# Two low parts per chunk made by accumulating DMAs, and one more layer-2 pair split, in a fused DLRM tower

## Chip, cores and metric

One core of one Trainium2 chip. The metric is device time in microseconds. In the trace, PE is TensorE, DVE is VectorE, ACT is ScalarE, POOL is GpSimd and SP is SyncE.

## What is computed

A batch of 2048 rows, 39 embedding gathers of 16 floats each, a three-layer compressed interaction network (CIN), and a small MLP on its output.

```python
e = jnp.stack([tbl_f[ids[:, f]] for f in range(39)], axis=1)     # (2048, 39, 16)
x0 = xk = e
for W, b in ((w0, b0), (w1, b1), (w2, b2)):                       # CIN
    z = relu(einsum('bhd,bkd,hks->bsd', x0, xk, W) + b[None, :, None])
    xk, direct = z[:, :64], z[:, 64:]                             # last layer: all of z is direct
logit = sum(concatenate(directs, axis=1), axis=-1)                # (2048, 256)
y = relu(relu(concat(logit, dense_ctx) @ W_top1 + b1) @ W_top2 + b2) @ W_top3
```

## The kernel before

The work goes in 64 chunks. A chunk is 128 batch rows by 4 of the 16 embedding lanes, so 512 columns; four chunks (`q` = 0 to 3) make one step `t` of 128 rows. Each layer of a chunk is a list of items. For layers 1 and 2 an item is a **pair**: DVE multiplies replicated input rows (`x0rep`) by the maps of the layer below into a 128 x 1024 product, and PE contracts its two 128 x 512 halves with two weight tiles into a PSUM sum `ps_z`.

A pair has one of three kinds (`KINDS1`, `KINDS2`, ten pairs each).

- **WHOLE**: PE multiplies the fp32 product by fp32 weights (L852).
- **V**: the product stands in PSUM (`ps_v`). ACT rounds it to `hi` (fp32r, L746), DVE makes `lo = product - hi` (L347, L349, L350), and PE makes three fp32r passes: `w_lo x hi` and `w_hi x hi` (L894), `w_hi x lo` (L868).
- **G**: the same, but the product stands in `prod` (SBUF) and POOL makes `lo` (L347).

Pair 4 of each layer (`STACKED`) needs one matmul less. The order of a chunk's items is written out by hand: the ten pairs of layer 1, then pairs 7, 8, 9 of layer 2 of the chunk *before* among the four layer-0 items of the chunk *after* (`MID = "TT0T000"`), then pairs 0 to 6 of layer 2 (the head). All engines walk this one list:

```python
ITEMS = LAYER1 + MIDDLE + HEAD
```

Layer 2's head starts on `maps2`, which ACT makes from layer 1's sum (L734) as soon as PE has contracted the last pair of layer 1. Layer 1 of the next chunk starts on `maps1`, which ACT makes after head pair 5 and which needs the layer-0 items. PE holds a pair's low pass back by one item: it contracts the high part of item k, then the high part of item k+1, then the low part of item k (`held`, `low_passes`).

Buffers are rings shared by all chunks: `prod` has 8 slots, `hi` 6 and `lo` 4. PE's `s_used` frees `hi` and `lo`. ACT also copies the transposed rows (`x0stack`, L728), issues their store (L362) and the load of the rotations (L381), and rectifies the direct halves (L739). POOL also issues the 39 indirect gathers of the step after next, one or two behind each of its low parts (L486), and sums the lanes before its eighth low part of a chunk (`lane_sums`, L499 to L519). SP issues the loads of `x0rep`, three to a pair, each pair's as soon as its product has been made (L405).

Of the kernel before, what the change touches and what calls it, by code (L numbers as in the profile page):

```python
# [41 lines left out]
Q = D // LANES  # L42
# [38 lines left out]
ALU = mybir.AluOpType  # L81
ACT = mybir.ActivationFunctionType
# [3 lines left out]

WHOLE, V, G = "whole", "V", "G"
KINDS1 = [V, G, WHOLE, G, V, G, WHOLE, G, V, WHOLE]  # L90
KINDS2 = [V, G, WHOLE, G, V, WHOLE, G, G, V, G]
MID = "TT0T000"
HEAD2 = I1 - MID.count("T")
LAYER1 = [(1, j, kind) for j, kind in enumerate(KINDS1)]
# [10 lines left out]
def count(items, kinds):  # L105
    return sum(kind in kinds for _, _, kind in items)


NI = len(ITEMS)
NS = count(ITEMS, (V, G))  # L110
STORED = (WHOLE, G)
NP = count(ITEMS, STORED)
WHOLE1, WHOLE2 = ([j for _, j, kind in layer if kind == WHOLE] for layer in (LAYER1, LAYER2))
SPLIT1, SPLIT2 = ([j for _, j, kind in layer if kind != WHOLE] for layer in (LAYER1, LAYER2))
ALL = (WHOLE, V, G)

assert KINDS1[STACKED] != WHOLE and KINDS2[STACKED] != WHOLE
assert Q % 2 == 0 and NP * Q % PRODS == 0 and NS * Q % HIS == 0 and NS * Q % LOS == 0 and len(TAIL) == 3
assert 2 * H1 <= len(SPLIT1) * 2 * S and M1 * H2 <= len(SPLIT2) * 2 * S


# [49 lines left out]

def rows_of(j):
# [7 lines left out]
def dlrm_tower(nc, tables, ids, dense_t, ident, w0a, w0b, w1_whole, w2_whole, w_split, cin_bias, wt1, wt1d, bt1,  # L180
               wt2, bt2, wt3, x0rows, logits, out):
    with ExitStack() as ctx:
# [6 lines left out]
        def sem(name):  # L189
            return ctx.enter_context(nc.semaphore(name))  # L190
# [120 lines left out]

        def wait_lo(eng, c, k):

            kind = items_of(c)[k][2]
            eng.wait_ge(s_lov if kind == V else s_log, upto(c, k, (kind,)))

        def wait_split_free(eng, c, k, buffers):

            past = back(c, k, buffers, (V, G))
            if past:  # L320
                eng.wait_ge(s_used, upto(*past))

        def slot_of(q, c, k, kinds, buffers):

            own = count(items_of(c)[:k], kinds)
            if isinstance(c, int) and c < 0:
                return own
            return (before(c if isinstance(c, int) and c == 0 else Q + q, kinds) + own) % buffers

        def split_slot(q, c, k, buffers):  # L330

            return slot_of(q, c, k, (V, G), buffers)

        def product_of(q, c, k):

            if items_of(c)[k][2] == V:
                return ps_v[:, :, :]
            return prod[:, slot_of(q, c, k, STORED, PRODS), :, :]

        def make_lo(eng, op, c, q, k, done):  # L340

            eng.wait_ge(s_hi, upto(c, k, (V, G)))
            wait_split_free(eng, c, k, LOS)
            low, high = lo[:, split_slot(q, c, k, LOS), :, :], hi[:, split_slot(q, c, k, HIS), :, :]
# [137 lines left out]
        def _(pool):  # L482
# [7 lines left out]
            def lane_sums(t, q):  # L490
# [16 lines left out]
                if q == Q - 1:  # L507
# [4 lines left out]
                    else:  # L512
# [6 lines left out]
                    pool.tensor_tensor(into[:, 1, :], kept_half[:, 0:P], kept_half[:, P:half], ALU.add) \  # L519
                        .then_inc(s_add, 1)  # L520

            def step(t, q, tile=None, i=None):

                c = Q * t + q
                items = items_of(c)
                mine = [k for k, (_, _, kind) in enumerate(items) if kind == G]

                start, summed = GATHER_PLACE if q == 2 else 0, SUM_PLACE
                fields = list(QUARTERS[i]) if tile is not None else []
                for n, k in enumerate(mine):  # L530
                    if n == summed and (not isinstance(c, int) or c > 0):
                        lane_sums(*((t, q - 1) if q else (t - 1, Q - 1)))
                    if n == start and fields:
                        pool.wait_ge(s_ids[i], 16 * (tile + 1))
                        pool.nop(nofuse=True)
                        pool.wait_ge(s_spread, ROT * tile)
                        pool.nop(nofuse=True)
                    make_lo(pool, pool.tensor_tensor, c, q, k, s_log)
                    if n >= start and fields:
                        take = -(-len(fields) // (len(mine) - n))  # L540
                        gather(i, fields[:take])
                        fields = fields[take:]
                assert not fields
# [21 lines left out]

        @block.vector
        def _(dve):
            def wait_prod_free(c, k):

                if items_of(c)[k][2] == V:  # L570
                    past = back(c, k, 1, (V,))
                    if past:
                        wait_lo(dve, *past)
                    return
                past = back(c, k, PRODS, STORED)
                if past is None:
# [25 lines left out]
            def product(c, q, k):  # L602

                layer, j, _ = items_of(c)[k]
                out = product_of(q, c, k)
                wait_prod_free(c, k)
                if layer == 0:
                    rotate(c + 1, j, out)
                    return
                chunk, parity, maps, made = c, q % 2, maps1, s_maps1  # L610
                if layer == 2:
                    maps, made = maps2, s_maps2
                    if j >= HEAD2 and k < at(c, 2, 0):
# [89 lines left out]
        def _(act):  # L703
# [38 lines left out]
            def round_hi(c, q, k):  # L742

                act.wait_ge(s_prod, upto(c, k))
                wait_split_free(act, c, k, HIS)
                nc.scalar.activation(hi[:, split_slot(q, c, k, HIS), :, :], product_of(q, c, k),  # L746
                                     ACT.Copy).then_inc(s_hi, 1)

            def step(t, q):
                c = Q * t + q  # L750
# [40 lines left out]
            for q in range(Q):  # L791
# [1 line left out]
            end = CHUNKS - 1  # L793
            act.wait_ge(s_dense, 32)
            act.wait_ge(s_used, upto(end, max(k for k, item in enumerate(items_of(end)) if item[2] != WHOLE
                                              and split_slot(Q - 1, end, k, HIS) < 3)))
# [41 lines left out]
        def _(pe):  # L838
# [35 lines left out]
            def contract(c, q, k, counted=True):  # L874
# [10 lines left out]
                if kind == WHOLE:  # L885
# [4 lines left out]
                hi_slot, row = split_slot(q, c, k, HIS), split_row(layer, j)  # L890
                pe.wait_ge(s_hi, upto(c, k, (V, G)))
# [171 lines left out]
```

## Time and profile before

| | |
|---|---|
| median of 3 runs | 2460.04 us (2459.7 to 2463.76) |
| the profiled execution | 2457.64 us, span 2455.8 us |
| PE busy | 2352.2 us, 96% |
| DVE busy | 2258.8 us, 92% |
| POOL busy | 2089.4 us, 85% |
| ACT busy | 1377.8 us, 56% |
| DMA | 466.71 MB, 190 GB/s over the span |

The shares are over the whole span, in which the first 100 us are a ramp and the last 150 us hold the MLP. Between 100 and 2300 us PE is busy for 2181.53 of 2200 us, DVE for 2134.91 and POOL for 1956.99. The span less its two ends is 62 nearly equal chunks. The granted clock is 0.99 to 1.00 in that stretch.

### The profile page before, as it was taken

How to read it: one execution, taken by the hardware profiler on the slowest of the kernel's cores; microseconds unless marked ns; L12 is line 12 of the kernel's file. 1: busy time of each engine (PE TensorE's matmuls, PEld its weight loads, DVE VectorE, ACT ScalarE, POOL GpSimd, SP SyncE). 2: the span in 40 equal slices, each digit the busy share in tenths (PEclk: the TensorE clock that was granted, in tenths of full speed). 3: DMA queues.
4: the chain of work that ended last, by engine and by line, in shares of the span. 5: the costliest groups of instructions: out<-in, count | busy, mean ns of one | idle time of the engine just before them, and what ended most of it. 6: DMA issues, size and time to landing. Idle time of an engine off the chain costs nothing.

```text
span 2455.8 us, 35439 instructions
## 1 busy us (share of the span) xinstructions
PE 2352.2 (96%) x8280; PEld 1537.5 (63%) x8280; DVE 2258.8 (92%) x2137; ACT 1377.8 (56%) x1520; POOL 2089.4 (85%) x1364
## 2 busy tenths in 40 slices
PE   0799999999999999999999999999999999999989
PEld 0366666666666666666666666666666666666656
DVE  0599999999999999999999999999999999999982
ACT  1355555656555565655556565555656555565555
POOL 7689899898999989899998989999898999976660
PEclk9999999999999999999999999999999999999999
DMA  2767667766776776666676667667666666766640
GB/s 67 210 194 208 195 192 203 202 196 203 206 196 191 207 203 197 205 208 193 193 210 199 197 205 207 195 191 209 199 199 204 204 193 194 210 198 196 202 123 0
DMA packets 166936, 466.71 MB, mean 190 GB/s; under 512 B 53483, under 2 KB 67947, under 8 KB 159258
## 3 DMA queue, kind: packets, MB, share of 16 engines
q1 hardware_dynamic: 133850, 349.03, 50.9%
q10 hardware_dynamic: 13020, 111.62, 11.6%
q0 software_dynamic: 19968, 5.15, 2.4%
q14 instruction: 85, 0.70, 0.1%
q8 instruction: 13, 0.21, 0.0%
HBM read 455.78 MB, written 9.84 MB: 190 GB/s over the span
## 4 chain that ended last, share of the span: by engine, by line
PE 79%; POOL 10%; issue 6%; DVE 1%; ACT 1%; DMA 1%; SPq 1%; POOLq 0%; DVEq 0%; ACTq 0%
PE ps_z L852 32%; PE ps_z L894 27%; PE ps_z L868 16%; POOL lo L347 5%; POOL emb L486 4%; PE ps_x L844 1%; SPq L405 1%; DMA x0rep<-x0rows 1%; ACT hi L746 1%; PE ps_z L984 0%; DVE ps_v L618 0%; ACT direct L739 0%; PE ps_z L949 0%; PE ps_z L948 0%; PE ps_z L947 0%
## 5 line engine op out<-in xcount | busy, mean ns | idle before, releaser
L347 POOL TENSOR_TENSOR lo<-prod,hi 128x1024 fp32r<-128x1024 f32 x576 | 1382.2, 2400 | 169.9 <-ACT hi L746 117.8
L618 DVE TENSOR_TENSOR prod<-x0rep,maps 128x1024 f32<-128x1024 f32 x896 | 1063.6, 1215 | 16.4 <-DMA x0rep<-x0rows 11.7
L852 PE MATMUL ps_z<-prod,w_sb 128*128 128x512 f32 (+1 forms) x2176 | 1011.5, 594 | 12.4 <-DVE prod L598 12.4
L746 ACT ACTIVATE hi<-prod 128x1024 fp32r<-128x1024 f32 x576 | 610.3, 1060 | 465.5 <-DVE prod L618 441.6
L894 PE MATMUL ps_z<-hi,w_lo 128*128 128x512 f32 x1792 | 765.2, 427 | 12.0 <-ACT hi L746 6.3
L868 PE MATMUL ps_z<-lo,w_hi 128*128 128x512 f32 x1792 | 693.6, 468 | 18.8 <-POOL lo L347 17.0
L894 PE MATMUL ps_z<-hi,w_hi 128*128 128x512 f32 x1792 | 709.7, 396 | 0.0
L486 POOL DMA_INDIRECT emb<-tbl,ids_sb x624 | 598.8, 960 | 123.7 <-issue 101.8
L852 PEld LDWEIGHTS ps_z<-prod,w_sb 128*128 128x128 f32 (+1 forms) x2176 | 412.6, 190 | 364.2 <-issue 306.1
L746 ACT ACTIVATE hi<-ps_v 128x1024 fp32r<-128x1024 f32 x384 | 392.8, 1023 | 225.7 <-DVE ps_v L618 213.7
L618 DVE TENSOR_TENSOR ps_v<-x0rep,maps 128x1024 f32<-128x1024 f32 x384 | 470.6, 1225 | 52.8 <-issue 27.0
L868 PEld LDWEIGHTS ps_z<-lo,w_hi 128*128 128x128 f32 x1792 | 335.1, 189 | 222.8 <-issue 130.3
L894 PEld LDWEIGHTS ps_z<-hi,w_lo 128*128 128x128 f32 x1792 | 338.0, 189 | 118.0 <-issue 23.2
L894 PEld LDWEIGHTS ps_z<-hi,w_hi 128*128 128x128 f32 x1792 | 338.2, 189 | 101.5 <-issue 29.1
L347 DVE TENSOR_TENSOR lo<-ps_v,hi 128x1024 fp32r<-128x1024 f32 x256 | 311.8, 1218 | 1.2 <-ACT hi L746 1.2
L598 DVE TENSOR_TENSOR prod<-ps_x,x0rot 117x1024 f32<-117x1024 f32 (+1 forms) x256 | 266.4, 1082 | 18.4 <-DMA x0rot<-x0rows 18.4
L734 ACT ACTIVATE maps<-ps_z,cb_sb 64x512 f32<-64x512 f32 x256 | 166.8, 651 | 188.0 <-PE ps_z L852 183.3
L739 ACT ACTIVATE direct<-ps_z,cb_sb 64x512 f32<-64x512 f32 x128 | 87.4, 683 | 110.9 <-DVE prod L618 86.7
L349 DVE TENSOR_TENSOR lo<-ps_v,hi 128x512 fp32r<-128x512 f32 x128 | 88.0, 687 | 4.5 <-issue 4.4
L844 PE MATMUL ps_x<-ident_sb,emb_rot 128*117 128x128 f32 x256 | 38.9, 275 | 54.6 <-ACT emb_rot L719 54.6
L350 DVE TENSOR_TENSOR hi<-ps_v,hi 64x512 fp32r<-64x512 f32 x128 | 88.9, 694 | 1.7
L844 PEld LDWEIGHTS ps_x<-ident_sb,emb_rot 128*117 128x117 f32 x256 | 37.2, 182 | 61.8 <-issue 55.6
(70 smaller groups left out, 604.3 us busy)
## 6 DMA issues: line engine op xcount, KB each, us to landing
x0rep<-x0rows SPq DMA_DIRECT2D x640, 256.0 KB, 4.3
x0rep<-x0rows SPq DMA_DIRECT2D x1280, 128.0 KB, 4.4
x0rot<-x0rows ACTq DMA_DIRECT2D x62, 1638.0 KB
emb<-tbl,ids_sb POOLq DMA_INDIRECT x624
x0rows<-x0stack ACTq DMA_DIRECT2D x62, 78.0 KB
x0rows<-x0stack ACTq DMA_DIRECT2D x62, 42.0 KB
x0rep<-w_split SPq DMA_DIRECT2D x1, 1920.0 KB, 7.7
logits<-logit SPq DMA_DIRECT2D x15, 128.0 KB
```

What stands on the lines that cost most here:

```text
L347: op(low, product, high.bitcast(F32), ALU.subtract).then_inc(done, 1)
L349: op(low[:, 0, :], product[:, 0, :], high[:, 0, :].bitcast(F32), ALU.subtract)
L350: op(high[HALF:, 1, :], product[HALF:, 1, :], high[HALF:, 1, :].bitcast(F32), ALU.subtract) \
L486: pool.indirect_dma_start(emb[:, f, :], None, tables[f][:, :], bass.IndirectOffsetOnAxis(ap=ids_sb[:, f:f + 1], axis=0)).then_inc(s_gather ...
L598: nc.vector.tensor_tensor(out[0:ROWS0, 0:tiles, :], ps_x[0:ROWS0, None, :].broadcast_to([ROWS0, tiles, CHUNK]), x0rot[0:ROWS0, 2 * j:2 * j ...
L618: nc.vector.tensor_tensor(out, pair(parity, j), twice(maps), ALU.mult) \
L734: nc.scalar.activation(maps[half:half + HALF, :], z[rows:rows + HALF, :], ACT.Relu, bias=cb_sb[rows:rows + HALF, layer:layer + 1]).then_in ...
L746: nc.scalar.activation(hi[:, split_slot(q, c, k, HIS), :, :], product_of(q, c, k), ACT.Copy).then_inc(s_hi, 1)
L844: last = nc.tensor.transpose(ps_x[0:ROWS0, P * d:P * (d + 1)], emb_rot[:, LANES * q + d, :], ident_sb[:, :])
L852: last = nc.tensor.matmul(z[:, :], w[0:rows, tile, :], x[0:rows, i, :], start=first and i == 0, stop=final and i == len(tiles) - 1)
L868: last = nc.tensor.matmul(z[:, :], w, x, start=False, stop=j == I1 - 1 and i == len(passes) - 1)
L894: nc.tensor.matmul(z[:, :], w[:, row, i, :], hi[:, hi_slot, i, :], start=j == 0 and i == 0 and w is w_lo, stop=False)
```

## The change

A fourth kind, **A**, replaces G in pairs 1 and 3 of layer 2, and pair 2 of layer 2, which was WHOLE, becomes G. For a pair of kind A the product stands in `prod`, ACT rounds it to `hi` as before and then writes the product a second time, negated and rounded, into the `lo` slot; POOL issues one DMA that adds the fp32 product onto that slot, so `lo = product - hi`. Its completion has a semaphore of its own per pair, on which PE waits before the low pass and DVE before it reuses the product's slot.

A chunk now has 16 split pairs instead of 15, so the ring of six `hi` slots no longer closes after a step of four chunks (64 turns). The new class `Ring` goes round 11 times, twice with one slot fewer.

```diff
-WHOLE, V, G = "whole", "V", "G"
+WHOLE, V, G, A = "whole", "V", "G", "A"
+SPLIT = (V, G, A)
 KINDS1 = [V, G, WHOLE, G, V, G, WHOLE, G, V, WHOLE]
-KINDS2 = [V, G, WHOLE, G, V, WHOLE, G, G, V, G]
+KINDS2 = [V, A, G, A, V, WHOLE, G, G, V, G]
...
+class Ring:
+
+    def __init__(self, kinds, buffers):
+        self.kinds, self.turns = kinds, count(ITEMS, kinds) * Q
+        rounds = -(-self.turns // buffers)
+        short = rounds * buffers - self.turns
+        self.slots = [i for n in range(rounds)
+                      for i in range(buffers - ((n + 1) * short // rounds - n * short // rounds))]
...
         def wait_lo(eng, c, k):
 
-            kind = items_of(c)[k][2]
+            _, j, kind = items_of(c)[k]
+            if kind == A:
+                eng.wait_ge(s_added[j], 16 * (c + 1))
+                return
             eng.wait_ge(s_lov if kind == V else s_log, upto(c, k, (kind,)))
...
+            def add_product(c, q, k):
+
+                pool.wait_ge(s_minus, upto(c, k, (A,)))
+                pool.nop(nofuse=True)
+                pool.dma_start(lo[:, LO_RING.slot(q, c, k), :, :].rearrange("p a n -> p (a n)").bitcast(F32),
+                               product_of(q, c, k).rearrange("p a n -> p (a n)"), accum_op=ALU.add) \
+                    .then_inc(s_added[items_of(c)[k][1]], 16)
...
-                mine = [k for k, (_, _, kind) in enumerate(items) if kind == G]
+                mine = [k for k, (_, _, kind) in enumerate(items) if kind in (G, A)]
...
-                    make_lo(pool, pool.tensor_tensor, c, q, k, s_log)
+                    if items[k][2] == A:
+                        add_product(c, q, k)
+                    else:
+                        make_lo(pool, pool.tensor_tensor, c, q, k, s_log)
...
             def round_hi(c, q, k):
 
                 act.wait_ge(s_prod, upto(c, k))
-                wait_split_free(act, c, k, HIS)
-                nc.scalar.activation(hi[:, split_slot(q, c, k, HIS), :, :], product_of(q, c, k),
+                wait_split_free(act, c, q, k, HI_RING)
+                nc.scalar.activation(hi[:, HI_RING.slot(q, c, k), :, :], product_of(q, c, k),
                                      ACT.Copy).then_inc(s_hi, 1)
+                if items_of(c)[k][2] == A:
+                    wait_split_free(act, c, q, k, LO_RING)
+                    nc.scalar.activation(lo[:, LO_RING.slot(q, c, k), :, :], product_of(q, c, k), ACT.Copy,
+                                         scale=-1.0).then_inc(s_minus, 1)
```

ACT's queue at the head of layer 2, before the change: from the two halves of `maps2` to those of `maps1`. The four `hi` are pairs 0, 1, 3 and 4 (line 746 is line 786 in the changed kernel, 728 is 768, 362 is 391, 739 is 779).

```order
L734 ACTIVATE maps<-ps_z,cb_sb 64x512 [waits s_used,s_prod]
L734 ACTIVATE maps<-ps_z,cb_sb 64x512
L746 ACTIVATE hi<-ps_v 128x1024 [waits s_used,s_prod]
L746 ACTIVATE hi<-prod 128x1024 [waits s_used,s_prod]
L728 ACTIVATE x0stack<-ps_x 117x512 [waits s_store,s_xt]
L362 DMA x0rows<-x0stack 39x512 [waits s_stack,s_prod]
L362 DMA x0rows<-x0stack 21x512
L739 ACTIVATE direct<-ps_z,cb_sb 64x512
L746 ACTIVATE hi<-prod 128x1024 [waits s_used,s_prod]
L746 ACTIVATE hi<-ps_v 128x1024 [waits s_used,s_prod]
L734 ACTIVATE maps<-ps_z,cb_sb 64x512 [waits s_used]
```

The same place with the change. Line 790 is the negated rounding.

```order
L786 ACTIVATE hi<-ps_v 128x1024 [waits s_used,s_prod]
L786 ACTIVATE hi<-prod 128x1024 [waits s_used,s_prod]
L790 ACTIVATE lo<-prod 128x1024 [waits s_used]
L768 ACTIVATE x0stack<-ps_x 117x512 [waits s_store,s_xt]
L391 DMA x0rows<-x0stack 39x512 [waits s_stack,s_prod]
L391 DMA x0rows<-x0stack 21x512
L786 ACTIVATE hi<-prod 128x1024 [waits s_used,s_prod]
L779 ACTIVATE direct<-ps_z,cb_sb 64x512
L786 ACTIVATE hi<-prod 128x1024 [waits s_used,s_prod]
L790 ACTIVATE lo<-prod 128x1024 [waits s_used]
L786 ACTIVATE hi<-ps_v 128x1024 [waits s_used,s_prod]
L774 ACTIVATE maps<-ps_z,cb_sb 64x512 [waits s_used]
```

Three ACTIVATE instructions of 128 x 1024 have come in between pair 0's rounding and `maps1`: two negated roundings and the `hi` of pair 2. POOL's queue at the same place of a chunk that sums lanes, before: pair 1's low part, a gather, the lane sums, pair 3's low part, a gather, pair 6's.

```order
L347 TENSOR_TENSOR lo<-prod,hi 128x1024 [waits s_used]
L486 DMA emb<-tbl,ids_sb 128x16
L494 REGISTER_ALU
L125 ISA [waits s_direct1,s_direct0]
L502 TENSOR_TENSOR lanesum<-lanesum,direct 128x256 [waits s_add]
L503 REGISTER_ALU
L504 TENSOR_TENSOR lanesum<-lanesum,direct 128x256 [waits s_add]
L505 REGISTER_ALU
L342 REGISTER_ALU [waits s_add]
L321 REGISTER_ALU [waits s_hi]
L347 TENSOR_TENSOR lo<-prod,hi 128x1024 [waits s_used]
L486 DMA emb<-tbl,ids_sb 128x16
```

With the change (line 376 is the subtraction, 515 the gather, 555 the new DMA):

```order
L555 DMA lo<-prod 128x1024 [waits s_minus]
L515 DMA emb<-tbl,ids_sb 128x16
L523 REGISTER_ALU
L127 ISA [waits s_direct1,s_direct0]
L531 TENSOR_TENSOR lanesum<-lanesum,direct 128x256 [waits s_add]
L532 REGISTER_ALU
L533 TENSOR_TENSOR lanesum<-lanesum,direct 128x256 [waits s_add]
...
L376 TENSOR_TENSOR lo<-prod,hi 128x1024 [waits s_used]
L515 DMA emb<-tbl,ids_sb 128x16
L553 REGISTER_ALU
L555 DMA lo<-prod 128x1024 [waits s_minus]
```

The DMA of pair 3 stands behind pair 2's subtraction and a gather, and waits for ACT's second negated rounding.

## Rows read from the trace of the kernel before

**Rows 1.** The page: busy time, share of the span and instructions of each engine.

```profile
PE 2352.2 (96%) x8280; PEld 1537.5 (63%) x8280; DVE 2258.8 (92%) x2137; ACT 1377.8 (56%) x1520; POOL 2089.4 (85%) x1364
```

**Rows 2.** Windows of three chunks (q = 0, 1, 2) and of 10 us.

```profile
core 0: us, PE busy (x) PEld busy (x) DVE busy (x) ACT busy (x) POOL busy (x), PEclk, DMA share, GB/s
1115.11:1151.48 36.37, 35.80 (x127) 23.34 (x127) 35.91 (x35) 20.04 (x22) 33.57 (x24) 1.00 0.66 202
1151.48:1187.00 35.52, 35.52 (x127) 23.40 (x127) 34.01 (x33) 23.51 (x25) 30.66 (x20) 1.00 0.68 197
1187.00:1222.50 35.50, 35.50 (x128) 23.36 (x127) 34.83 (x34) 20.03 (x22) 33.05 (x22) 1.00 0.67 203
1120.00:1130.00 10.00, 10.00 (x33) 5.89 (x32) 9.74 (x11) 7.04 (x10) 9.11 (x9) 1.00 0.91 265
```

**Rows 3.** The chain that ended last, in one chunk: start us, us, what.

```profile
1149.76 1.72 PE ps_z L852 x4
...
1157.81 4.29 PE ps_z L852 x10
1162.11 1.86 PE ps_z L894 x8
1163.97 0.47 PE ps_z L868 x2
...
1166.62 1.40 PE ps_z L894 x6
...
1187.00 1.86 PE ps_z L894 x8
```

**Rows 4.** Timeline of PE: start us, us, instruction, idle before it and releaser.

```profile
1148.57 1.20 PE L868 MATMUL ps_z<-lo,w_hi 128*128 128x512 f32 x4 [0.57 <-POOL lo L347]
```

**Rows 5.** Timeline of DVE: layer 1's and layer 2's pair 0.

```profile
1127.89 1.23 DVE L618 TENSOR_TENSOR ps_v<-x0rep,maps 128x1024 f32<-128x1024 f32 x1 [0.22 <-DVE hi L350]
...
1152.94 1.23 DVE L618 TENSOR_TENSOR ps_v<-x0rep,maps 128x1024 f32<-128x1024 f32 x1 [1.18 <-issue]
...
1164.26 1.23 DVE L618 TENSOR_TENSOR ps_v<-x0rep,maps 128x1024 f32<-128x1024 f32 x1 [0.21 <-DVE hi L350]
```

**Rows 6.** Timeline of ACT (ACTq: its DMA issues), head of layer 2.

```profile
1155.32 1.06 ACT L746 ACTIVATE hi<-prod 128x1024 fp32r<-128x1024 f32 x1
1156.45 0.60 ACT L728 ACTIVATE x0stack<-ps_x 117x512 f32<-117x512 f32 x1
1157.19 1.55 ACTq L362 DMA_DIRECT2D x0rows<-x0stack  x2
1158.78 0.68 ACT L739 ACTIVATE direct<-ps_z,cb_sb 64x512 f32<-64x512 f32 x1 [1.73 <-DVE prod L618]
1159.37 1.04 ACT L746 ACTIVATE hi<-prod 128x1024 fp32r<-128x1024 f32 x1
...
1162.14 1.32 ACT L734 ACTIVATE maps<-ps_z,cb_sb 64x512 f32<-64x512 f32 x2 [0.83 <-PE ps_z L852]
```

**Rows 7.** Timeline of POOL: a gather; lane sums in three chunks.

```profile
1123.69 0.74 POOL L502 TENSOR_TENSOR lanesum<-lanesum,direct 128x256 f32<-128x256 f32 x1
...
1127.14 2.39 POOL L347 TENSOR_TENSOR lo<-prod,hi 128x1024 fp32r<-128x1024 f32 x1
...
1155.70 0.95 POOL L486 DMA_INDIRECT emb<-tbl,ids_sb  x1 [0.16 <-issue]
...
1160.19 0.74 POOL L499 TENSOR_TENSOR lanesum<-direct 128x256 f32<-128x256 f32 x1
1161.25 2.39 POOL L347 TENSOR_TENSOR lo<-prod,hi 128x1024 fp32r<-128x1024 f32 x1 [0.32 <-PE ps_z L852]
...
1196.19 0.74 POOL L502 TENSOR_TENSOR lanesum<-lanesum,direct 128x256 f32<-128x256 f32 x1
...
1198.06 2.40 POOL L347 TENSOR_TENSOR lo<-prod,hi 128x1024 fp32r<-128x1024 f32 x1 [0.32 <-POOL lanesum L504]
```

**Rows 8.** Loads of x0rep on SP's queue (128 and 256 KB): issue ns, then landing.

```profile
L405 SPq DMA_DIRECT2D x0rep<-x0rows x1920: 308/495/2407, 63.5 to 2345.8; - x192
...
DMA to landing us min/median/max: 3.3/4.4/12.9
```

More of the change, by code:

```diff
@@ L109 @@
 NI = len(ITEMS)
-NS = count(ITEMS, (V, G))
-STORED = (WHOLE, G)
+NS = count(ITEMS, SPLIT)
+STORED = (WHOLE, G, A)
 NP = count(ITEMS, STORED)
@@ L114 @@
 SPLIT1, SPLIT2 = ([j for _, j, kind in layer if kind != WHOLE] for layer in (LAYER1, LAYER2))
-ALL = (WHOLE, V, G)
+ALL = (WHOLE, V, G, A)
+ADDED = [j for _, j, kind in LAYER2 if kind == A]
 assert KINDS1[STACKED] != WHOLE and KINDS2[STACKED] != WHOLE
-assert Q % 2 == 0 and NP * Q % PRODS == 0 and NS * Q % HIS == 0 and NS * Q % LOS == 0 and len(TAIL) == 3
+assert Q % 2 == 0 and len(TAIL) == 3
 assert 2 * H1 <= len(SPLIT1) * 2 * S and M1 * H2 <= len(SPLIT2) * 2 * S
@@ L169, in back, with turn, slot, user_before @@
         c, k = c - 1, len(items_of(c - 1))
+class Ring:
[5 more added lines that the diff above has]
+                      for i in range(buffers - ((n + 1) * short // rounds - n * short // rounds))]
+        assert len(self.slots) == self.turns and short <= rounds
+    def turn(self, q, c, k):
+        own = count(items_of(c)[:k], self.kinds)
+        if isinstance(c, int) and c < 0:
+            return own
+        return (before(c if isinstance(c, int) and c == 0 else Q + q, self.kinds) + own) % self.turns
+    def slot(self, q, c, k):
+        return self.slots[self.turn(q, c, k)]
+    def user_before(self, q, c, k):
+        turn, n = self.turn(q, c, k), 1
+        while self.slots[(turn - n) % self.turns] != self.slots[turn]:
+            n += 1
+        return back(c, k, n, self.kinds)
+PROD_RING = Ring(STORED, PRODS)
+HI_RING = Ring(SPLIT, HIS)
+LO_RING = Ring(SPLIT, LOS)
 def rows_of(j):
@@ L280, in dlrm_tower @@
         s_log = sem("s_log")
+        s_minus = sem("s_minus")
+        s_added = {j: sem(f"s_added{j}") for j in ADDED}
         s_used = sem("s_used")
@@ L312, in wait_lo, with wait_split_free @@
         def wait_lo(eng, c, k):
-            kind = items_of(c)[k][2]
+            _, j, kind = items_of(c)[k]
+            if kind == A:
+                eng.wait_ge(s_added[j], 16 * (c + 1))
+                return
             eng.wait_ge(s_lov if kind == V else s_log, upto(c, k, (kind,)))
-        def wait_split_free(eng, c, k, buffers):
-            past = back(c, k, buffers, (V, G))
+        def wait_split_free(eng, c, q, k, ring):
+            past = ring.user_before(q, c, k)
             if past:
                 eng.wait_ge(s_used, upto(*past))
[L323 to L332, printed above, removed]
         def product_of(q, c, k):
@@ L337, in product_of @@
                 return ps_v[:, :, :]
-            return prod[:, slot_of(q, c, k, STORED, PRODS), :, :]
+            return prod[:, PROD_RING.slot(q, c, k), :, :]
         def make_lo(eng, op, c, q, k, done):
-            eng.wait_ge(s_hi, upto(c, k, (V, G)))
-            wait_split_free(eng, c, k, LOS)
-            low, high = lo[:, split_slot(q, c, k, LOS), :, :], hi[:, split_slot(q, c, k, HIS), :, :]
+            eng.wait_ge(s_hi, upto(c, k, SPLIT))
+            wait_split_free(eng, c, q, k, LO_RING)
+            low, high = lo[:, LO_RING.slot(q, c, k), :, :], hi[:, HI_RING.slot(q, c, k), :, :]
             product = product_of(q, c, k)
@@ L567, in _, with wait_prod_free @@
         def _(dve):
-            def wait_prod_free(c, k):
+            def wait_prod_free(c, q, k):
                 if items_of(c)[k][2] == V:
@@ L574, in wait_prod_free @@
                     return
-                past = back(c, k, PRODS, STORED)
+                past = PROD_RING.user_before(q, c, k)
                 if past is None:
@@ L605, in product @@
                 out = product_of(q, c, k)
-                wait_prod_free(c, k)
+                wait_prod_free(c, q, k)
                 if layer == 0:
@@ L795, in _ @@
             act.wait_ge(s_used, upto(end, max(k for k, item in enumerate(items_of(end)) if item[2] != WHOLE
-                                              and split_slot(Q - 1, end, k, HIS) < 3)))
+                                              and HI_RING.slot(Q - 1, end, k) < 3)))
             nc.scalar.activation(dense_st, dense_in, ACT.Copy).then_inc(s_dense_hi, 1)
@@ L860, in low_passes @@
                 z, row = (ps_z0, ps_z1, ps_z2)[layer], split_row(layer, j)
-                lo_slot = split_slot(q, c, k, LOS)
+                lo_slot = LO_RING.slot(q, c, k)
                 wait_lo(pe, c, k)
@@ L864, in low_passes @@
                 if j == STACKED:
-                    stack = hi[:, split_slot(q, c, k, HIS), 1, :]
+                    stack = hi[:, HI_RING.slot(q, c, k), 1, :]
                     passes[1:] = [(w_lo[:, row, 1, :], stack), (w_hi[:, row, 1, :], stack)]
@@ L889, in contract @@
                     return
-                hi_slot, row = split_slot(q, c, k, HIS), split_row(layer, j)
-                pe.wait_ge(s_hi, upto(c, k, (V, G)))
+                hi_slot, row = HI_RING.slot(q, c, k), split_row(layer, j)
+                pe.wait_ge(s_hi, upto(c, k, SPLIT))
                 for i in range(1 if j == STACKED else 2):
```

## The prediction

> **What bounds the kernel now.** I read the page's busy shares first, then windows, then the chain, then the timelines of one chunk. The shares show PE fullest and DVE close behind [rows 1]. The windows by chunk are to be read for whether PE is ever idle: the chunks q = 1 and q = 2 take 35.52 and 35.50 us with PE busy for all of it, and chunk q = 0 takes 36.37 us with PE busy 35.80 [rows 2]. The chain gives PE's prices: a WHOLE pair 1.72 us, the high part of a split pair 0.93 (1.86 for two), its low part 0.47 [rows 3]. The chunk from 1151.48 to 1187.00 is all such pieces. Four chunks make 36.37 + 3 x 35.53 = 142.96, so 35.74 us a chunk on average. What q = 0 loses is a wait of PE for POOL's low part [rows 4]; POOL has its longest lane sums there, 1123.69 to 1127.14 [rows 7].
>
> PE is not alone. Call E the end of PE's layer 1 (1151.48, where the piece of 1149.76 ends [rows 3]). ACT makes `maps2` from it and DVE's pair 0 of layer 2 starts at E + 1.46, after an idle of 1.18 [rows 5]. From there DVE takes 11.32 us to layer 1's pair 0 (1164.26) and 25.05 - 1.18 = 23.87 us on to the next pair 0 of layer 2 (1127.89 to 1152.94 less that idle) [rows 5]. So DVE's own round is 35.2 us, 0.3 us short of PE's. Everything in the head of layer 2 depends on E. A delay of PE or DVE between E and the next E is made good only out of this 0.3 us.
>
> **What the change takes away.** Pair 2 of layer 2 costs PE 0.93 + 0.47 = 1.40 instead of 1.72 us: PE needs 35.52 - 0.32 = 35.20 us a chunk, 20 us over 62 chunks. POOL loses one subtraction of 2.39 us net (two become DMAs, one is new) and gains two DMA issues. The trace has no direct DMA on POOL; the nearest is the indirect gather at 0.95 + 0.16 idle [rows 7], so I take 1.1 each. That is 0.2 us less work for POOL. DVE keeps its instructions. For PE alone this would be the end: 35.2.
>
> **What it adds to ACT's queue.** Times are those of the chunk at 1151.48. ACT rounds pair 1 at 1155.32 [rows 6]. Behind it now stand the negated copy, taken at the same 1.06, to 1157.4; `x0stack` 0.60 to 1158.0; the two issues of the store, 1.55 and a gap of 0.14, to 1159.7; pair 2's rounding to 1160.8; the direct half to 1161.4; pair 3's rounding and negation, each about 1.0 back to back, to 1163.5; pair 4's rounding to 1164.4; and `maps1`, 1.32, to 1165.7. Before, `maps1` ended at 1163.46, ahead of DVE, which came to layer 1's pair 0 at 1164.26 [rows 5, 6]. Now DVE waits 1.5 us there. Its round becomes 35.2 + 1.5 = 36.7 us. This floor does not depend on the DMA: 36.7 - 35.74 = +0.96 us a chunk, +60 us in 62.
>
> **The two DMAs.** Pair 1: POOL has issued its gather by 1156.66 and waits for the negation until 1157.4. PE needs the result behind the high parts of pairs 0, 1 and 2 and the low part of pair 0: 1162.11 + 3 x 0.93 + 0.47 = 1165.37 [rows 3]. That leaves 8.0 us. What is queued on POOL behind the issue is a gather, the lane sums and pair 2's subtraction.
>
> Pair 3: POOL goes on with issue 1.1 (1158.5), gather (1159.5), lane sums 1.06 (1160.6), pair 2's subtraction once its `hi` is there at 1160.8 (1163.2) and a gather (1164.4), and issues then; the negation at 1163.5 is earlier. PE asks for it after low 1, high 3, low 2 and high 4 (0.47, a `STACKED` pair: 1.40 - 0.93 [rows 3]): 1165.37 + 0.47 + 0.93 + 0.47 + 0.47 = 1167.71. That leaves 3.3 us from issue to landing. The lane sums differ by chunk: 1.06 us at q = 1, 1.87 at q = 2 and 3, 3.45 at q = 0 [rows 7], so the room is 3.3, 2.7, 2.7 and 1.2 us, with a mean of 2.5.
>
> The landing time L is the number that the trace does not show. A load of `x0rep` of 128 or 256 KB lands 3.3 us after issue at the least, 4.4 in the median, 12.9 at the most [rows 8]. Between 1120 and 1130 the 16 engines move 265 GB/s at a share of 0.91 [rows 2], so 290 GB/s when full. The least load, 128 KB, is 0.45 us of that, so 2.85 us are fixed; POOL's issue (0.95) is longer than SP's 0.50 by 0.45. The product is 512 KB, 1.8 us. A plain copy alone would thus land in 2.85 + 0.45 + 1.8 = 5.1 us. The engines must read the product and the old content of the slot and write once. If reads set the rate it is 1.8 more: L = 6.9, which I take. The ends are 3.3 (the least load) and 12.9 (the greatest). The transfers fall in the burst of `x0rep` loads, when the share is 0.91 [rows 2], which speaks for more than 5.1.
>
> On this the Trainium skill, "Collectives: The Full Stack", in its account of why reduce-scatter runs at half the rate of all-gather, says that an add in the DMA takes two reads for one write through the same ring. No row here shows an accumulating transfer; by that rule too the transfer time is doubled, and with the rate of a plain copy L would be 5.1 in place of 6.9 and the chunk 37.8 in place of 39.6 us.
>
> **The sum.** A chunk lasts 35.2 + L - 2.5 = 39.6 us with L = 6.9, more than the floor of 36.7. Against 35.74 it is +3.86, times 62 = +239 us. On the profiled execution's 2457.6 us that makes 2697, and the median of the runs is 2.4 us above that execution: 2699 us. DMA load is no bound by itself: 0.67 x 35.6 = 24 us of a chunk is busy, and two transfers of 3.6 make 31.2 of 39.6.
>
> **Rivals.**
>
> *ACT's queue alone sets the pace* (L up to 4.0 us). The DMA lands nearly in time and DVE's wait for `maps1` decides: 36.7 us a chunk, 2460 + 60 = 2520 us. For it: x0rep's median of 4.4 [rows 8]. Against: four times the bytes of the least load, and an addition.
>
> By the fit in the Trainium skill, "DMA: Bandwidth & Descriptors", section on the anatomy of a GpSimd DMA, 2.0 us and bytes over 436 GB/s, 512 KB would take an estimated 3.2 us. The trace's least x0rep load took 3.3 us for a quarter to half of it, so I give that rule little; by it this rival would hold.
>
> *Faster.* The point from which it decides is pair 3's landing by 1167.7 and `maps1` by 1164.3. That needs L under 3.3 (under 1.2 at q = 0) and ACT's three new instructions, 3.1 us, to fit in gaps. ACT was idle 0.83 ahead of `maps1` [rows 6]; the rest of its run there had only small gaps. If it held, PE's 0.32 x 62 = 20 us and a little of q = 0's 0.85 us would be gained: 2437 us. For it: ACT and the DMA engines have the lowest shares.
>
> *The accumulation is far dearer*, L of 11 us or more, when pair 1's landing is late too and `x0rep` loads fall behind it. At L = 12.9 [rows 8] a chunk is 45.6 us and the kernel 3070 us. For it: the shared burst. Against: the mean load on the engines leaves a third free.
>
> *POOL.* If a direct issue costs 2 us instead of 1.1, pair 3's comes 0.9 to 1.8 us later: 2770 to 2820 us. This is inside the range.
>
> **Chances.** Pair 3's landing as the pace, L between 4 and 11: 0.68, its own range 2520 to 2950. ACT's queue alone: 0.12 (2520). Far dearer: 0.10. Faster 0.07; within 0.2% 0.03 (0.2%, 5 us, is about what a measurement of this kernel can tell from no change). Slower is 0.90. The range goes from just below the ACT case, 2515, to 2900 (L = 10.1); that leaves out the 0.10 below and about as much above.
>
> **What the changed profile would show.** PE waiting each chunk at the low pass of pair 3 for a DMA that ends `lo<-prod`, 4 to 5 us, least at q = 1 and most at q = 0, and none or nearly none at pair 1; ACT in one unbroken run from pair 0's rounding to `maps1`; a landing of about 7 us in the DMA table; PE's busy time down by some 20 us; DVE's idle time at layer 2's pair 0 grown. If PE waits for ACT or DVE instead, or the landing is under 4 us, the forecast is wrong in its main term; if the landing is right and the chunk still under 38 us, then the order from E to the DMA is not the serial one I took.

## The result, and the profile after

The changed kernel takes 3016.55 us (3004.06 to 3020.72, 4 runs) against 2461.9 for the kernel before (4 runs): 1.2246 times as long, 95% interval 1.222 to 1.2271. The direction and the place of the wait were forecast. The forecast of 2699 us and the range up to 2900 lie below the result.

The page of the changed kernel answers [rows 1]. PE should have 20 us less to do and is busy 150 us *longer*; its mean clock over the run is 0.921, against 0.997 before.

```profile
span 3011.4 us, 36107 instructions
PE 2501.7 (83%) x8408; PEld 1624.0 (54%) x8408; DVE 2284.8 (76%) x2137; ACT 1555.1 (52%) x1712; POOL 2075.8 (69%) x1428
q0 software_dynamic: 38400, 72.27, 13.5%
lo<-prod POOLq DMA_DIRECT2D x128, 512.0 KB, 8.6
```

The waits (who waited for whom, total us, times, longest) name the new DMA first; before, PE waited for no DMA in the loop.

```profile
PEld ps_z L912 <- DMA lo<-prod: 472.1, 127, 8.4
...
PE ps_z L912 <- DMA lo<-prod: 416.6, 119, 8.0
ACT hi L786 <- PE ps_z L912: 412.7, 180, 9.6
POOL lo L376 <- PE ps_z L912: 386.6, 190, 6.6
DVE lo L378 <- PE ps_z L912: 333.4, 124, 6.6
```

The first two rows are one wait in PE's two queues, not to be added. The next three are for PE's low passes, which come late when PE waits for the DMA. The DMA row and PE's busy time nearly make up the whole loss: 416.6 us of waiting and 149.5 us of busy time, less the 17.0 us for which PE waited for POOL's low parts before, are 549 of the 556 us by which the span grew. The chain (start us, us, what) shows one chunk, q = 1 again, with E = 1406.09. It answers [rows 3]:

```profile
1404.37 1.72 PE ps_z L896 x4
1406.09 1.86 PE ps_z L938 x8
...
1415.90 0.95 ACT hi L786
1416.85 0.96 ACT lo L790
...
1418.47 0.38 POOL emb L515
1418.85 0.59 issue
1419.43 8.15 DMA lo<-prod
1427.59 0.04 issue
1427.63 1.22 PE ps_z L912 x2
1428.85 2.79 PE ps_z L896 x4
1431.64 0.70 PE ps_z L912 x3
...
1448.45 1.86 PE ps_z L938 x8
```

Pair 3's DMA is issued at 1419.43, E + 13.34, and lands 8.15 us later; PE takes it at E + 21.54. PE's next E is 1448.45, so the chunk lasts 42.36 us. POOL's timeline, which answers [rows 7], shows why the issue is no earlier: pair 1's DMA, a gather, the lane sums, pair 2's subtraction and a gather stand ahead of it, with idle times of 0.15 to 0.32 us between them.

```profile
1412.50 0.97 POOL L555 DMA_DIRECT2D lo<-prod  x1 [4.58 <-ACT lo L790]
1413.78 1.05 POOL L515 DMA_INDIRECT emb<-tbl,ids_sb  x1 [0.30 <-issue]
1414.79 0.81 POOL L528 TENSOR_TENSOR lanesum<-direct 128x256 f32<-128x256 f32 x1
1415.91 2.40 POOL L376 TENSOR_TENSOR lo<-prod,hi 128x1024 fp32r<-128x1024 f32 x1 [0.32 <-PE ps_z L896]
1418.47 0.96 POOL L515 DMA_INDIRECT emb<-tbl,ids_sb  x1 [0.15 <-issue]
1419.43 1.01 POOL L555 DMA_DIRECT2D lo<-prod  x1
```

PE's clock is in windows of the same chunk: E to where PE would ask, the wait, the 4.7 us behind it, and the rest. The last two rows are the wait and the 4.7 us behind it in the next chunk.

```profile
core 0: us, PE busy (x) PEld busy (x) DVE busy (x) ACT busy (x) POOL busy (x), PEclk, DMA share, GB/s
1406.09:1422.30 16.21, 15.95 (x59) 10.43 (x59) 13.19 (x14) 12.62 (x16) 10.18 (x10) 1.00 0.74 189
1422.30:1427.60 5.30, 0.56 (x3) 0.12 (x1) 5.30 (x5) 2.74 (x3) 3.07 (x2) 0.99 1.08 262
1427.60:1432.30 4.70, 4.67 (x10) 2.71 (x11) 2.44 (x3) 1.10 (x2) 2.35 (x1) 0.65 0.93 276
1432.30:1448.45 16.15, 16.15 (x61) 11.14 (x60) 14.38 (x15) 9.92 (x9) 13.76 (x9) 1.00 0.48 149
1464.70:1471.10 6.40, 0.70 (x3) 0.21 (x2) 6.16 (x6) 2.79 (x3) 3.67 (x3) 0.79 1.06 273
1471.10:1475.80 4.70, 4.66 (x8) 2.52 (x9) 1.68 (x2) 1.02 (x1) 3.21 (x2) 0.56 0.83 323
```

Two readings matter. During the wait the DMA engines are full (a share of 1.08 at 262 GB/s). And when PE starts again, its granted clock is 0.65 in the mean, a part of the time at 1.2 GHz; pair 5, WHOLE, takes 2.79 us where it took 1.72. In this chunk the clock still reads 0.99 in the wait. In the next three, with longer waits, it has fallen before the wait is over (0.79, 0.76 and 0.72 in windows of the wait) and is 0.56, 0.69 and 0.50 behind it.

**Where the time went.** Four chunks in a row, from the chain (E is 1406.09, 1448.45, 1492.38 and 1537.38):

| chunk | length | issue after E | landing | PE goes on at | late by | pair 5 |
|---|---|---|---|---|---|---|
| q = 1 | 42.36 | 13.34 | 8.2 | E + 21.54 | 5.31 | 2.79 |
| q = 2 | 43.93 | 14.18 | 8.5 | E + 22.69 | 6.46 | 3.22 |
| q = 3 | 45.00 | 14.16 | 10.2 | E + 24.41 | 8.18 | 2.58 |
| q = 0 | 46.27 | 16.16 | 8.1 | E + 24.26 | 8.03 | 3.41 |

Late is counted from E + 16.23, where the forecast had PE ask (1167.71 less 1151.48). In the first chunk PE's own row shows 4.77 us of idle time: it asked at about E + 16.8, in part because it had waited 0.26 us for pair 1's DMA. The mean chunk is 44.39 us, and it is 35.2 of PE's work, 7.0 of being late, 1.3 of pair 5 at the lower clock (3.00 less 1.72) and 0.75 in pair 3's low pass behind the wait (1.22 for 0.47); 0.1 is left. Times 62, (44.39 - 35.74) gives 536 of the 556 us by which the span grew.

### The profile page after: what moved, and what is told of

Its sections match the earlier page's. It is cut to its first block, busy times and chain, and to the rows that moved or that the text cites. A ratio compares the mean times of both kernels' runs of the same rounds, so it can differ in the third digit from the quotient of the medians.

```text
span 3011.4 us, 36107 instructions
## 1 busy us (share of the span) xinstructions
PE 2501.7 (83%) x8408; PEld 1624.0 (54%) x8408; DVE 2284.8 (76%) x2137; ACT 1555.1 (52%) x1712; POOL 2075.8 (69%) x1428
## 3 DMA queue, kind: packets, MB, share of 16 engines
q0 software_dynamic: 38400, 72.27, 13.5%
q10 hardware_dynamic: 13020, 111.62, 10.1%
## 4 chain that ended last, share of the span: by engine, by line
PE 50%; DMA 19%; issue 10%; DVE 6%; ACT 5%; POOL 5%; ACTq 1%; POOLq 0%; DVEq 0%
DMA lo<-prod 19%; PE ps_z L896 18%; PE ps_z L938 17%; PE ps_z L912 13%; DVE prod L638 4%; ACT lo L790 3%; POOL emb L515 2%; DVE prod L658 2%; ACT hi L786 1%; ACTq L391 1%; ACT direct L779 1%; POOL lo L376 1%; POOL lanesum L531 1%; POOL lanesum L533 0%; ACT x0stack L768 0%
## 5 line engine op out<-in xcount | busy, mean ns | idle before, releaser
L376 POOL TENSOR_TENSOR lo<-prod,hi 128x1024 fp32r<-128x1024 f32 x512 | 1228.6, 2401 | 429.2 <-PE ps_z L912 386.6
L658 DVE TENSOR_TENSOR prod<-x0rep,maps 128x1024 f32<-128x1024 f32 x896 | 1067.4, 1215 | 145.2 <-DMA x0rep<-x0rows 140.1
L912 PE MATMUL ps_z<-lo,w_hi 128*128 128x512 f32 x1920 | 772.3, 485 | 421.5 <-DMA lo<-prod 416.6
L786 ACT ACTIVATE hi<-prod 128x1024 fp32r<-128x1024 f32 x640 | 677.9, 1059 | 716.8 <-DVE prod L658 420.2
L896 PE MATMUL ps_z<-prod,w_sb 128*128 128x512 f32 (+1 forms) x1920 | 986.2, 648 | 11.2 <-DVE prod L638 11.2
L938 PE MATMUL ps_z<-hi,w_lo 128*128 128x512 f32 x1920 | 819.6, 427 | 15.5 <-ACT hi L786 10.6
L938 PE MATMUL ps_z<-hi,w_hi 128*128 128x512 f32 x1920 | 761.6, 397 | 0.0
L912 PEld LDWEIGHTS ps_z<-lo,w_hi 128*128 128x128 f32 x1920 | 371.4, 200 | 656.1 <-DMA lo<-prod 472.1
L938 PEld LDWEIGHTS ps_z<-hi,w_lo 128*128 128x128 f32 x1920 | 365.0, 190 | 128.1 <-issue 38.7
L938 PEld LDWEIGHTS ps_z<-hi,w_hi 128*128 128x128 f32 x1920 | 363.8, 189 | 109.2 <-issue 30.1
L378 DVE TENSOR_TENSOR lo<-ps_v,hi 128x512 fp32r<-128x512 f32 x128 | 88.5, 691 | 335.9 <-PE ps_z L912 333.4
L555 POOL DMA_DIRECT2D lo<-prod x128 | 125.9, 984 | 298.3 <-ACT lo L790 275.3
L790 ACT ACTIVATE lo<-prod 128x1024 fp32r<-128x1024 f32 x128 | 133.8, 1045 | 0.0
```

Of the source, the lines that this page charges most:

```text
L555: pool.dma_start(lo[:, LO_RING.slot(q, c, k), :, :].rearrange("p a n -> p (a n)").bitcast(F32), product_of(q, c, k).rearrange("p a n -> p ...
L786: nc.scalar.activation(hi[:, HI_RING.slot(q, c, k), :, :], product_of(q, c, k), ACT.Copy).then_inc(s_hi, 1)
L790: nc.scalar.activation(lo[:, LO_RING.slot(q, c, k), :, :], product_of(q, c, k), ACT.Copy, scale=-1.0).then_inc(s_minus, 1)
L896: last = nc.tensor.matmul(z[:, :], w[0:rows, tile, :], x[0:rows, i, :], start=first and i == 0, stop=final and i == len(tiles) - 1)
```

## Experiments

Each ran beside the kernel before (2455 to 2460 us); the ratios are with their 95% interval. The theory: issue time plus landing, against the time at which PE asks, sets each chunk. The rivals: ACT's queue and the rings of 16 split pairs; the addition in the DMA; load on the DMA engines.

| run | us | ratio |
|---|---|---|
| split only | 2559.51 | 1.0399 [1.0364, 1.0435] |
| DMAs only | 2763.3 | 1.1227 [1.1177, 1.1278] |
| pair 1's DMA only | 2559.08 | 1.0398 [1.0343, 1.0453] |
| plain copies | 2959.56 | 1.2025 [1.1896, 1.2154] |
| 8 KB added | 2816.51 | 1.1473 [1.1418, 1.1527] |
| light loads | 2688.69 | 1.0952 [1.092, 1.0984] |
| sums late | 2933.53 | 1.1949 [1.1886, 1.2013] |
| filler matmuls | 2906.21 | 1.1838 [1.1771, 1.1905] |
| light loads, sums late | 2636.75 | 1.0718 [1.0689, 1.0747] |
| before, DMA in the tail | 2602.68 | 1.0577 [1.0547, 1.0606] |
| before, gathers 10 10 8 11 | 2474.34 | 1.0075 [1.006, 1.009] |
| before, gathers 9 11 10 9 | 2459.73 | 1.0006 [0.9993, 1.0018] |

**The parts of the change.** The split pair without any DMA:

```diff
-KINDS2 = [V, A, G, A, V, WHOLE, G, G, V, G]
+KINDS2 = [V, G, G, G, V, WHOLE, G, G, V, G]
```

> Pair 2 of layer 2 split as in the change, pairs 1 and 3 kept with POOL's subtraction: no accumulating DMA, no negation. POOL then has 10 subtractions of 2.4 us, 10 gathers of 1.13 and 2.1 us of lane sums in the mean, 37.4 us a chunk, and sets the pace: 2460 + 62 x 1.7 = 2565 us. Rival (rings with 16 split pairs make waits of their own, as DVE's wait for the low slot of pair 4 suggests): well above 2600 us.

2559.51 us. POOL's tenth subtraction costs what its sum says. PE waits 90.0 us for POOL's low parts here, 17.0 before. DVE does wait 89.2 us for PE to free a low slot, but the time shows no cost of the rings beyond POOL's sum. The DMAs without the split pair (`[V, A, WHOLE, A, ...]`):

> Pairs 1 and 3 of layer 2 by accumulating DMA, pair 2 left WHOLE as before. Theory (the landing of pair 3's DMA, 8.6 us after issue, sets each chunk's length): about as slow as the change. ACT has no rounding and POOL no subtraction between the two DMAs, so pair 3's issue comes 2.4 us earlier or up to the wait for its negation, about 1.5 us on average; 62 x 1.5 = 93 us less than 3016, so near 2920 us. Rival (the extra split pair and its tighter rings do the harm): within 1% of 2462 us.

2763.3 us, between the theory (2920) and the rival (2462). PE waits 210.4 us for the DMAs, half as long as in the changed kernel. The POOL rows of one chunk show what the theory missed:

```profile
1171.88 0.97 POOL L555 DMA_DIRECT2D lo<-prod  x1 [1.38 <-ACT lo L790]
...
1176.66 0.91 POOL L555 DMA_DIRECT2D lo<-prod  x1 [0.88 <-ACT lo L790]
```

The second DMA follows the first after 4.8 us, in a chunk with 1.6 us of lane sums, where the changed kernel takes 7.75 (1454.88 to 1462.63), and 6.9 to 9.7 over its chunks. The two changes together cost more than their sum: 100 us for the split alone, 303 for the DMAs alone, 555 for both. Pair 2's subtraction, 2.4 us between the two DMAs, would be 150 us over 62 chunks, about the difference. That it is the cause is read from the order in POOL's queue and not shown by a run of its own. One DMA alone (`[V, A, WHOLE, G, ...]`):

> Only pair 1 of layer 2 by accumulating DMA, the rest as before. Issue at E + 6.4, landing 8.6 to 9 later, at E + 15.2; PE asks for it at E + 12.96 + 1.72, since pair 2 is WHOLE here, so E + 14.7: a stall of 0.5 us and POOL relieved by 1.1 us: 2470 to 2500 us. Rival (any accumulating DMA and negation costs several us a chunk through ACT's queue): above 2600 us.

2559.08 us, 60 us above the expected end. PE waits for the DMA 56.4 us in all, it is busy 30.3 us longer than before, and it waits 27.8 us for DVE's `kept` where it waited 5.6. DVE itself is held up by loads:

```profile
DVE prod L658 <- DMA x0rep<-x0rows: 99.9, 128, 2.4
```

This row was 11.7 us in the kernel before. It is 8.7 with the split only, 2.4 with 8 KB added (below) and 140.1 in the changed kernel. So the 512 KB of these DMAs delay the loads of `x0rep` beside them, for which the forecast's sum had no term. The median landing of the 128 KB loads does not measure this: it is 6.5 us here, but 4.4 in the changed kernel as before.

**What the landing is made of.**

```diff
-                               product_of(q, c, k)..., accum_op=ALU.add) \
+                               product_of(q, c, k)...) \
```

> The change with the two DMAs as plain copies of the same 512 KB from the same queue; nothing is added, so the low parts are wrong. Theory (the addition's second read costs the transfer time again): landing about 6.5 to 7 us instead of 8.6, chunks 2 us shorter, about 2890 us. Rival (landing is queueing behind the loads of x0rep and the fixed part, the addition is free): landing stays above 8 us, time within 1% of 3016 us.

Landing of the plain copies, under the same view of the changed kernel's DMA rows (us min/median/max), and the queue's share of the engines:

```profile
q0 software_dynamic: 38400, 72.27, 9.1%
DMA to landing us min/median/max: 3.3/8.8/11.1
```

The median did not fall at all (8.8; the changed kernel's is 8.6), and the time fell by 2%, so both expectations missed. The median holds pairs 1 and 3 alike, but pair 3's by itself says the same: where the chain shows it whole, it lands after 8.7 us in the mean here and 8.8 in the changed kernel. The addition does cost engine time: 13.5% less 2.0 for the gathers (2.4% of the 2455.8 us before), of 3011.4 us, over 128, is 2.7 us of all engines per DMA; 9.1% less 2.0, of 2970.6, is 1.65. That is 1.6 times, not twice, and it hardly moves the landing. Then both DMAs cut to 16 columns (`[:, 0:16]` on both sides):

> The change with both accumulating DMAs cut to 16 of 1024 columns (8 KB), so the low parts are wrong beyond them; ACT's negations, POOL's issues, the rings and the split pair stay. Theory (landing sets the pace): landing 3 to 4 us, pair 3's at about E + 18, PE's stall there 1 to 2 us: 2600 us. Floor by ACT's queue and the low ring, as DVE's pair 0 of layer 1 at E + 14.6 shows: 37.0 us a chunk, 2540 us. Rival (ACT's negations or the ring are the harm): above 2900 us.

```profile
1408.22 7.69 DMA lo<-prod
...
1454.28 6.19 DMA lo<-prod
...
1495.95 5.98 DMA lo<-prod
```

In these chunks of this kernel's chain a DMA of 8 KB takes 6 to 7.7 us at pair 3's place (4.0 at the least over the run); the shortest landing of either pair is 2.0, the median 5.3. So about half of pair 3's landing is waiting at engines that are full of other data: 6.1 us in the mean less 2.0, of 8.8. The time, 2816.51 us, is 200 us shorter, above the theory (2600) and below the rival (2900): the expected landing of 3 to 4 us was wrong for the same reason as the forecast. Then the other side: the same 512 KB DMAs, the loads of `x0rep` from chunk 2 on cut to 32 columns of a row.

> The change with SP's loads of x0rep from chunk 2 on cut to 32 columns of each row, so that their 5.1 MB a chunk become 0.3 MB (the products are of stale rows then). Theory (the landing of 8.6 us is mostly queueing beside these loads): the added DMAs land in 5 to 6 us, chunks get 3 us shorter, about 2800 us. Rival (the landing is the transfer's own): it stays above 8 us and the time within 1% of 3016 us.

```profile
lo<-prod POOLq DMA_DIRECT2D x128, 512.0 KB, 4.9
x0rep<-x0rows SPq DMA_DIRECT2D x1240, 8.0 KB, 2.0
```

The whole accumulating DMA lands in 4.9 us without these loads, and the kernel gains 328 us. Nearly all of it is PE's: PE waits 226 us less for the DMAs (190.5 for 416.6) and is busy 95 us less, at a mean clock of 0.971. Of the landing of 8.6 us, 3.7 are the company of the `x0rep` loads; the 4.9 still hold what the load of the rotations and the gathers may add.

**Issue time.** `SUM_PLACE = 7` to 9 in the changed kernel:

> The change with POOL's lane sums behind the DMA of pair 3 instead of ahead of pair 2's subtraction (SUM_PLACE 9). Theory (pair 3's time of issue counts one for one): the issue comes 0.9 us earlier at q = 1, 2 us at q = 2 and 3, 3.5 us at q = 0, less where the negation at E + 11.7 is awaited; 62 x 2 = 125 us, 2890 us. Rival (DMA load in the window sets the landing, whatever the issue): within 1% of 3016 us.

2933.53 us: 83 of the 125 us, and PE waits 82 us less for the DMAs (334.4 for 416.6). The waits show where a part went: a new row, 162.6 us of ACT's direct half behind POOL's `s_sum`.

```profile
ACT direct L779 <- POOLq L535: 162.6, 61, 3.3
```

Both savings together:

> The change with both the light loads of x0rep and the lane sums behind pair 3's DMA. Theory (stall = issue time + landing - the time at which PE asks): issue at E + 12.4 in the mean, landing 4.9, asked for at E + 16.2: a stall of 1.1 us, 36.3 us a chunk, so the floor of 37.0 us by the low ring and ACT's queue decides: 2460 + 62 x 1.3 = 2540 us. Rival (the two savings overlap, something else keeps the chunks long): no less than 2650 us.

2636.75 us, 52 under the light loads alone, nearer to the rival than to the theory. ACT waits for the sums again (162.5 us), and in one chunk pair 3's DMA is issued 11.8 us after DVE's pair 0, so E + 13.2 and not E + 12.4; PE still waits 2.49 there. So the time at which the DMA is issued and the landing do not add up as simply as the theory has it. The floor of 37 us was not reached, and it stays untested.

**The clock.**

```diff
                     if held is not None:
+                        if items[held][:2] == (2, 3) and ahead:
+                            pe.wait_ge(s_direct0, c + 2)
+                            for _ in range(20):
+                                nc.tensor.matmul(ps_z0[:, :], w_hi[:, 0, 0, :],
+                                                 hi[:, HI_RING.slot(q, c, held), 0, :], start=True, stop=True)
                         low_passes(c, q, held, 1 if kind != WHOLE else 2)
```

> The change with 20 extra fp32r matmuls of 128x512 (4.7 us at 0.233 each) into the free sum of layer 0, just ahead of PE's wait for pair 3's low part. Theory (after the wait PE runs slow, 2.8 to 3.4 us for pair 5 instead of 1.72): PE stays at its high clock, pair 5 takes 1.72 again, a chunk is 1 to 1.5 us shorter: 2930 us. Rival (what is lost beside the landing is a wait for something else): within 1% of 3016 us or slower.

In this kernel's PE timeline the fillers stand in the place of the wait:

```profile
1416.20 4.83 PE L960 MATMUL ps_z<-hi,w_hi 128*128 128x512 f32 x20
1422.61 0.73 PE L912 MATMUL ps_z<-lo,w_hi 128*128 128x512 f32 x2 [1.57 <-DMA lo<-prod]
1423.17 1.88 PE L896 MATMUL ps_z<-prod,w_sb 128*128 128x512 f32 x4
```

2906.21 us: 20 matmuls more in each chunk and 110 us faster. Pair 5 is back at its old length (1.88 in this view, which adds the pipelined end to 1.72), pair 3's low pass takes 0.73 for 1.22, and the mean clock is 0.982. The landing is no shorter (8.7 in the median), so the gain is PE's clock. It is not all of it: in one of four chunks in a row pair 5 still takes 2.81 us. The Trainium skill, "TensorE: Matmul & The Clock Gate", section "What's actually happening", says that the clock is set by how busy the engine has been recently. This case agrees: in the chunk at E = 1406.09 PE ran at 0.65 behind its idle wait, and work in the wait took that away.

**Another place, and the kernel before.** One accumulating DMA a chunk at pair 7 of layer 2, among the layer-0 items, in the kernel before (`wait_lo` waits for `16 * c` where the pair belongs to the chunk before):

> The kernel before with one accumulating DMA a chunk in another place: pair 7 of layer 2, which stands among the layer-0 items. Its product is ready 8.4 us before E and PE asks for the low part at E + 1.9. Theory (only landing against the time at which PE asks counts): negation done at E - 6.3, landing 7 to 8.6 us after the issue, a stall of 0 to 1.3 us a chunk, partly paid by POOL's 1.3 us less work: 2440 to 2540 us. Rival (one accumulating DMA costs about 100 us wherever it stands, as pair 1's did, by its load on the DMA engines): about 2560 us.

2602.68 us, above the theory and the rival. The landing is shorter there (6.7 in the median), but POOL reaches the issue only behind its other low parts and gathers, with next to no idle time ahead of it. The POOL rows and the chain:

```profile
1131.66 2.41 POOL L377 TENSOR_TENSOR lo<-prod,hi 128x1024 fp32r<-128x1024 f32 x1
1134.23 0.96 POOL L516 DMA_INDIRECT emb<-tbl,ids_sb  x1 [0.16 <-issue]
1135.19 1.00 POOL L556 DMA_DIRECT2D lo<-prod  x1
...
1135.19 6.66 DMA lo<-prod
1141.89 1.22 PE ps_z L913 x2
1143.11 2.85 PE ps_z L897 x4
```

I had taken the negation as the last thing before the issue and not POOL's place in its own queue. PE waits 105.3 us for the DMA and is busy 52.8 us longer; the layer-0 item behind the wait takes 2.85 us for 1.72. Last, two tries to remove the wait at q = 0 [rows 4] in the kernel before, by other shares of the gathers:

```diff
-QUARTERS = [range(F * i // 4, F * (i + 1) // 4) for i in range(4)]
+QUARTERS = [range(0, 10), range(10, 20), range(20, 28), range(28, 39)]
```

> The kernel before, its gathers split 10, 10, 8 and 11 over the four chunks of a step in place of 9, 10, 10 and 10. POOL's work at q = 0 falls from 36.4 to 34.1 us a chunk, under PE's 35.5, at q = 1 it rises to 35.1. Theory (PE's 0.85 us of waiting at q = 0 is POOL's long lane sums plus ten gathers): PE is busy all the time, 16 x 0.85 = 13 us less, 2448 us, a ratio of 0.994 to 0.996. Rival (the wait at q = 0 comes from elsewhere, or the uneven split moves it to q = 1): 0.999 to 1.003.

Slower by 0.75%. The windows of four chunks of this kernel show two in which PE waits instead of one; the other two take 35.54 us each:

```profile
1117.13:1153.47 36.34, 35.80 (x128) 23.32 (x127) 35.75 (x35) 20.05 (x22) 32.45 (x23) 1.00 0.70 204
...
1189.01:1225.61 36.60, 35.92 (x127) 23.24 (x127) 35.91 (x35) 20.05 (x22) 33.86 (x23) 1.00 0.71 199
```

With `range(0, 9), range(9, 20), range(20, 30), range(30, 39)`:

> The kernel before, gathers split 9, 11, 10, 9. The stretch that waits holds the head of q = 0 with the 3.45 us of lane sums and then layer 1 of q = 1; the first uneven split put two double gathers there. Now q = 1 has nine single ones, one fewer than before, and 1.27 us less of POOL's time in that stretch. Theory: its 0.85 us of waiting go, 16 x 0.85 = 13 us less, ratio 0.994 to 0.997. Rival (POOL's total decides, and q = 3 with 11 gathers becomes the chunk that waits): 0.999 to 1.005.

No difference. No version here beats the kernel before.

## Why the prediction was right and where it was wrong

**What bounds the kernel: right.** PE's prices and the dependence of layer 2's head on E came out as read. In the chunk at E = 1406.09 DVE's pair 0 starts at 1407.54 (E + 1.45) and pair 1's DMA is issued at E + 6.4, against 5.9 worked out.

**PE's saving and POOL's: right in size, without effect.** The split pair takes 1.40 us (0.93 and 0.47), but PE's busy time, forecast to fall by 20 us, rose by 150. A direct issue takes POOL 0.98 us and 0.30 of idle behind it, against 1.1 taken; the rival on dear issues falls.

**ACT's queue: right, with another wait beside it.** `maps1` ended at 1420.06, E + 13.97, against 14.2 worked out. DVE's wait came earlier, though: it now stands 1.75 us at the low part of pair 4, for the low pass of pair 0 to free its slot in the ring of four (the row of 333.4 us above), and its pair 0 of layer 1 starts at 1420.71, E + 14.6. I had not looked at who frees that slot when pair 2 takes one more. The forecast had the idle time at layer 2's pair 0 grow; it is 1.01 us there, for 1.18 before.

**The issue of pair 3: small.** The mean is E + 14.46 against 13.73: 0.73 us, from POOL's later start and the 0.30 us gaps.

**The step that failed: the landing L, and a missing term.** L was put at 6.9 us: a fixed 2.85, 0.45 of issue, 1.8 of transfer and 1.8 more for reading twice. It measured 8.7 in the four chunks. The working was wrong in kind too. Beside the loads the second read does not show in the landing: a plain copy lands at 8.8. A plain copy without the loads was not run. With the `x0rep` loads cut the accumulating DMA needs 4.9, less than the 6.9. What was left out of the number, though the text named it, is the company: the transfers fall in the burst of `x0rep` loads, and this is worth 3.7 us. So the 6.9 holds one term that was too large and lacks another, and the two errors cancelled in part. And I had no term for PE behind a wait: 1.3 us in pair 5 and 0.75 in the low pass, 2.05 us a chunk. The filler matmuls took away 110 us, 1.8 us a chunk, so this is mostly the clock.

The three sum to the miss: 39.6 forecast, + 1.8 (L), + 0.7 (issue), + 2.1 (PE), + 0.2 rest = 44.4, the measured mean. The rule cited from the Trainium skill, "Collectives: The Full Stack", section "Why ReduceScatter is half of AllGather", does not carry over to landing here: only engine time rose, 1.6 times. The fit in the Trainium skill, "DMA: Bandwidth & Descriptors", section "Anatomy of one DMA", gave an estimated 3.2 us, which is under the 4.9 measured with the `x0rep` loads cut.

**The rivals.** "Faster" did not come about. "The accumulation is far dearer" gave a time near the measured one (3070 us), but by a landing of 12.9 us, which did not occur; the longest was 11.2. "ACT's queue alone" would need a landing under 4 us; even 8 KB took 4.0 us at the least at that place, and 6.1 in the mean. The range ended at 2900, at L = 10.1, with nothing in it for PE's clock: too narrow at the top.

What stays open: how much of the remaining 4.9 us the load of the rotations adds, which was not cut; whether the second read would show in the landing where the engines have room; why the light loads and the late sums save less together than apart; and whether the chunk would stop at 37 us.

## What to carry to other kernels

A DMA that stands in for a compute step must be priced by its landing in the company that it will have at that moment, which the median of loads at other times does not give: take the window's DMA share, and if the engines are near full there, add a term for the queue (here 3.7 us on top of 4.9). The added transfer also delays the loads beside it (here DVE's waits for them rose from 11.7 to 140.1 us). Write the deadline of each result as a time after the event on which everything hangs, and count every instruction ahead of the issue in *that* engine's queue. If the result is late and the waiting engine is TensorE, add what its clock loses behind the wait.

## What the runs showed that was not expected

- TensorE's mean clock fell from 0.997 to 0.921 with waits of 5 to 8 us in each of the four chunks read; behind the wait the clock was 0.50 to 0.69 over 4.7 us, and 20 useless matmuls in the wait made the kernel 110 us faster.
- An added 512 KB took 2.7 us of all 16 engines, a plain copy 1.65, and both landed after 8.6 to 8.8 us; with the `x0rep` loads cut the added one landed after 4.9.
- A DMA of 8 KB took 6 to 7.7 us in a full window and 2.0 at the least.
- Accumulating DMAs of 512 KB made DVE wait 140.1 us for its loads in all, against 11.7 before and 2.4 with the same DMAs cut to 8 KB.
